# Centring W_in and W_out once on the chip, and a prologue that uses four PSUM banks

## The chip, the cores and the metric

One core of a Trainium2 chip runs the whole program. The metric is the device time of one execution in microseconds, the median of three runs. The core has five engines that run side by side and hand work over by semaphores: TensorE (PE) multiplies matrices into PSUM, VectorE (DVE) and ScalarE (ACT) work from SBUF and PSUM, GpSimd (POOL) from SBUF alone, and SyncE (SP) issues transfers. Each engine takes its instructions strictly in the order in which they are written.

## What is computed

One Mamba block and one mixture-of-experts block with low-rank experts, each between two layernorms with a residual, on x of 16 sequences x 512 positions x 256 features, in float32:

```
def _layernorm(x, axis=-1, eps=1e-05):
    m = jnp.mean(x, axis=axis, keepdims=True)
    v = jnp.var(x, axis=axis, keepdims=True)
    return (x - m) / jnp.sqrt(v + eps)

xz = x @ W_in.T
xc, z = jnp.split(xz, 2, axis=-1)          # 512 and 512 channels
xc = silu(conv1d_causal(xc, conv_w, 4 taps) + conv_b)
dBC = xc @ W_x.T                           # 64 | 16 | 16
delta = jax.nn.softplus(dBC[..., :64] @ W_dt.T + b_dt)
A = -jnp.exp(A_log)                        # 16 states per channel
deltaA = jnp.exp(delta[..., None] * A)
BX = delta[..., None] * Bm[:, :, None, :] * xc[..., None]
hs = scan over positions of h = deltaA * h + BX
y = jnp.einsum('bldn,bln->bld', hs, Cm) + Dp * xc
out = y * jax.nn.silu(z) @ W_out.T

x = x + _layernorm(_L0_attn_ref(_layernorm(x), ...))
x = x + _layernorm(_L0_ffn_ref(_layernorm(x), ...))
```

## The kernel before

`mamba_phase` and `ffn_phase` write one instruction stream for each engine. The change touches the Mamba phase alone.

**Tiles.** A sequence is 512 positions in four blocks of 128 (index j). The 512 inner channels are four chunks of 128 (index c or i), the 256 features two chunks (index e or k). `xs` holds the sequence's input with positions on partitions, `xn_t` its normalised transpose. `w_in` is kept as [feature, 2 chunks, 1024 outputs], `w_out` as [channel, 4 chunks, 256 features].

**One sequence.** For each of 16 states n: GpSimd makes `v` (the step times x, times B of this state; L390), TensorE transposes it into the four banks `bx_ps` (L752), ScalarE makes the decay `da` (L538), VectorE scans (L677, one instruction for each of four channel chunks, 64 a sequence), TensorE transposes the result into `ht_ps`, and VectorE (L663) or ScalarE (L556) multiplies by C and adds up into `y_acc` or `part`. GpSimd also issues DMAs (L377) that add `part` to `part_sum`.

**The pieces of other sequences.** Beside the scans of sequence m run the tail of m-1, the norm and residual of m-2, the preparation of m+1 and the statistics of m+2. Each is cut into pieces with a number q from 0 to 63 (66 at most); the tables `X_IN`, `GATE`, `CONV`, `SILU`, `NORM`, `NORM2` and so on say at which q a piece stands in its engine's stream, and q = 4n + i is the place of the scan beside it. The norm of x (L346, tile `xs`) and that of the block's output (L362, tile `o`) are each four GpSimd instructions with two vectors of scalars, mean and root: `NORM` puts the first at 53, 55, 57, 62, `NORM2` the second at 5 to 8. After `NORM2` come the residual (L367), at q = 11 to 15 the gate (L355), at 16 to 28 the twelve additions of the convolution (L330), and at 28 ScalarE's SiLU (L469), which waits for all twelve. The convolution's taps come from ScalarE (L457, L459), which reads the input product from the one bank `side[:, 0]`.

**The loop.** `over_tiles` writes the first two and the last two sequences out and loops over the twelve between.

**The prologue.** Before the first scan the same pieces run for sequence 0 alone, `prep(0, 0, q)`, with exceptions for it: the input products take `side[:, 0]` and `side[:, 1]` in turn (`x_bank`), VectorE convolves straight from the bank (`first_conv`, L701), adds up the step and makes u (`first_delta`, L707 and L709). ScalarE applies SiLU to all four chunks at once (L469), copies the low-rank step (`dt_raw`, L477), and makes softplus in four instructions for each chunk (L496 to L502). All products that follow the SiLU share the two banks of `side`. VectorE also makes the statistics and the norm of sequence 1 there (`norm(1, q)`, `normalise(1)`), with mean and root.

## Time and profile before

| | before |
|---|---|
| median of three runs | 3107.53 us (3107.19 to 3108.05) |
| the profiled execution | 3105.57 us, its span 3103.8 us |
| TensorE busy | 2886.4 us (93%) |
| VectorE busy | 2593.0 us (84%) |
| ScalarE busy | 2023.0 us (65%) |
| GpSimd busy | 1980.8 us (64%) |
| first scan starts | 65.74 us after the span's start |
| last scan of the Mamba part | about 1805 us |

A row of the trace gives the start in microseconds from the span's start, the duration, engine, line, operation, what it writes and reads, and in brackets how long the engine stood idle before it and what ended that. A matrix product in float32 is two TensorE instructions (passes) for each call in the source. The granted clock (PEclk) is 1.00 for 2.4 GHz and 0.50 for 1.2 GHz.

### The profile page before, as it was taken

The page shows a single profiled execution, that of the slowest core. Times are in us where ns is not written, and L with a number is a line of the kernel's source. Part 1 is how long each engine was busy: PE and PEld are TensorE (multiplying, and loading weights), DVE is VectorE, ACT ScalarE, POOL GpSimd, SP SyncE. Part 2 cuts the span into 40 slices and gives each one's busy share as a digit, 9 for nine tenths or more (in the row PEclk, how much of TensorE's full clock was granted, in tenths as well). Part 3 has the DMA queues.
Part 4 walks back from the last instruction along what each step waited for, and adds up shares of the span by engine and source line. Part 5 has one row for each costly group of instructions (what it writes and reads, how often), then busy time and mean ns, then how long its engine had stood idle before and what let it go on. Part 6 is the DMA issues. An engine that isn't in the chain of part 4 may idle for free.

```text
span 3103.8 us, 51668 instructions
## 1 busy us (share of the span) xinstructions
PE 2886.4 (93%) x17136; PEld 2299.7 (74%) x17136; DVE 2593.0 (84%) x3632; ACT 2023.0 (65%) x3299; POOL 1980.8 (64%) x2049
## 2 busy tenths in 40 slices
PE   7898999999899999999998789999999999999997
PEld 3677777777777777777777677888888888888886
DVE  4999999999999999999999977777777777777765
ACT  5888887888888788888878544444444444444443
POOL 1778788788878878887887545444444444444444
PEclk8999999999999999999999989999999999999999
DMA  1233333423333332333333320000000000000000
GB/s 46 55 69 76 72 72 76 85 59 76 76 77 67 75 83 62 75 75 76 69 69 85 77 90 21 21 21 21 21 21 21 21 21 21 21 21 21 15 14 21
DMA packets 67154, 160.33 MB, mean 52 GB/s; under 512 B 4112, under 2 KB 53520, under 8 KB 54224
## 3 DMA queue, kind: packets, MB, share of 16 engines
q0 software_dynamic: 13680, 99.62, 16.2%
q1 hardware_dynamic: 53216, 57.41, 5.7%
q8 instruction: 145, 2.38, 0.3%
q14 instruction: 113, 0.93, 0.1%
HBM read 40.62 MB, written 16.78 MB: 18 GB/s over the span
## 4 chain that ended last, share of the span: by engine, by line
PE 62%; DVE 15%; issue 9%; POOL 7%; ACT 6%; DVEq 0%; DMA 0%; POOLq 0%; ACTq 0%
PE bx_ps L1637 19%; PE side L747 11%; PE ht_ps L752 8%; PE bx_ps L752 7%; DVE h L677 5%; PE ht_ps L1637 5%; PE side L1641 5%; PE bx_ps L1641 4%; DVE y_acc L663 4%; POOL v L390 3%; POOL xc_zs L330 3%; ACT da L538 2%; PE side L836 2%; POOL work_b L355 1%; DVE f_rw L1476 1%
## 5 line engine op out<-in xcount | busy, mean ns | idle before, releaser
L677 DVE TENSOR_TENSOR_SCAN h<-da,bx_ps 128x512 f32<-128x512 f32 x1024 | 1219.3, 1208 | 102.8 <-PE bx_ps L752 44.4
L390 POOL TENSOR_SCALAR v<-u_t,bc 128x512 f32<-128x512 f32 x1024 | 713.3, 792 | 162.5 <-PE bx_ps L752 102.3
L1247 POOL TENSOR_TENSOR f_aw<-f_a,f_rw_all 128x512 f32<-128x512 f32 x256 | 336.5, 1315 | 668.2 <-DVE f_a L1589 388.1
L752 PE MATMUL ht_ps<-ident,h 128*128 128x128 f32 x4096 | 630.4, 277 | 95.5 <-DVE y_acc L663 68.5
L538 ACT ACTIVATE da<-delta,a_neg 128x512 f32<-128x512 f32 x1024 | 698.9, 718 | 5.3 <-DVE h L677 5.1
L752 PEld LDWEIGHTS bx_ps<-ident,v 128*128 128x128 f32 x4096 | 489.1, 142 | 250.8 <-issue 154.6
L752 PE MATMUL bx_ps<-ident,v 128*128 128x128 f32 x4096 | 626.6, 276 | 22.8 <-POOL v L390 22.3
L752 PEld LDWEIGHTS ht_ps<-ident,h 128*128 128x128 f32 x4096 | 466.2, 142 | 147.8 <-DVE h L677 93.0
L1595 DVE TENSOR_TENSOR f_a_parts<-f_a,f_a_parts 128x512 fp32r<-128x512 f32 x256 | 245.9, 961 | 220.7 <-ACT f_a_parts L1365 220.7
L663 DVE SCALAR_TENSOR_TENSOR y_acc<-ht_ps,bc,y_acc 128x512 f32<-128x512 f32 x512 | 371.6, 726 | 1.6 <-PE ht_ps L752 1.4
L556 ACT ACTIVATE part<-ht_ps,bc 128x512 f32<-128x512 f32 x384 | 262.3, 683 | 123.0 <-PE ht_ps L752 122.9
L1365 ACT ACTIVATE f_a_parts<-f_a 128x512 fp32r<-128x512 f32 x256 | 161.7, 632 | 262.9 <-DVE f_a L1589 137.3
L747 PE MATMUL side<-xn_t,w_in 128*128 128x512 f32 x512 | 269.3, 611 | 38.6 <-ACT xc_zs L459 30.8
L1359 ACT ACTIVATE f_silu<-bx_ps 128x512 f32<-128x512 f32 x256 | 153.1, 598 | 177.8 <-PE bx_ps L1637 100.4
L1589 DVE TENSOR_TENSOR f_a<-f_silu,bx_ps 128x512 f32<-128x512 f32 x256 | 175.0, 684 | 67.2 <-PE bx_ps L1637 47.2
L330 POOL TENSOR_TENSOR xc_zs<-xc_zs,tap 128x511 f32<-128x511 f32 x180 | 208.9, 1169 | 14.1 <-ACT xc_zs L459 8.0
L1249 POOL TENSOR_TENSOR f_aw<-f_aw 128x512 f32<-128x512 f32 x128 | 207.2, 1619 | 10.0
L1349 ACT ACTIVATE f_aw_parts<-f_aw 128x512 fp32r<-128x512 f32 x128 | 80.7, 630 | 199.3 <-POOL f_aw L1249 199.1
L1637 PE MATMUL ht_ps<-f_a_parts,f_a 128*128 128x512 f32 x768 | 207.9, 406 | 2.2 <-DVE f_a_parts L1595 2.2
L1641 PEld LDWEIGHTS side<-f_w_down,f_aw_parts 128*128 128x128 f32 x1536 | 200.5, 190 | 12.1 <-DVE f_aw_parts L1576 1.3
L1637 PE MATMUL bx_ps<-f_x_t,f_w_up 128*128 128x512 f32 x768 | 208.3, 406 | 0.3 <-ACT f_silu L1359 0.3
L1641 PE MATMUL side<-f_w_down,f_aw_parts 128*128 128x256 f32 x1536 | 203.4, 282 | 0.9 <-DVE f_aw_parts L1576 0.9
(192 smaller groups left out, 4654.7 us busy)
## 6 DMA issues: line engine op xcount, KB each, us to landing
part_sum<-part POOLq DMA_DIRECT2D x95, 1024.0 KB, 7.0
xs<-in_x SPq DMA_DIRECT2D x16, 512.0 KB, 8.2
xr<-in_x SPq DMA_DIRECT2D x16, 512.0 KB, 3.9
x_between<-xr SPq DMA_DIRECT2D x16, 512.0 KB, 2.9
f_xg<-x_between SPq DMA_DIRECT2D x16, 512.0 KB, 3.9
f_xr<-x_between SPq DMA_DIRECT2D x16, 512.0 KB, 4.9
out<-f_o SPq DMA_DIRECT2D x16, 512.0 KB, 2.9
w_in<-in_w_in SPq DMA_DIRECT2D x1, 1024.0 KB, 5.8
```

Source lines behind the costliest of these rows:

```text
L330: nc.gpsimd.tensor_tensor(xc[:, par, c, back:T], xc[:, par, c, back:T], tap[:, c % 2, TAPS - 1 - back, 0:T - back], ALU.add).then_inc(conv ...
L390: nc.gpsimd.tensor_scalar(v[:, n % 2, j], u_t[:, par, j], bc[:, par, j, n:n + 1], 1.0, ALU.mult, ALU.mult).then_inc(v_ready, 1)
L538: nc.scalar.activation(da[:, n % 2, i], delta[:, par, i], ACT.Exp, scale=a_neg[:, i, n:n + 1])\
L556: nc.scalar.activation(to, ht_ps[i % 2], ACT.Copy, scale=scale).then_inc(part_ready, 1)
L663: nc.vector.scalar_tensor_tensor(y_acc[:, i], ht_ps[i % 2], scale, y_acc[:, i], ALU.mult, ALU.add).then_inc(y_done, 1)
L677: nc.vector.tensor_tensor_scan(h[:, n % 2, i], da[:, n % 2, i], bx_ps[i][:, :], 0.0, ALU.mult, ALU.add).then_inc(scan_done, 1)
L747: return nc.tensor.matmul(out, lhs, rhs, start=start, stop=stop)
L752: last = nc.tensor.transpose(out[:, i * P:(i + 1) * P], b, ident[:, :])
L1247: nc.gpsimd.tensor_tensor(aw[:, k], a[:, k], rw_all[par][:, k], ALU.mult).then_inc(aw_step, 1)
L1595: nc.vector.tensor_tensor(a_parts[:, k, 1], a[:, k], a_parts[:, k, 0].bitcast(F32), ALU.subtract).then_inc(al_ready, 1)
L1637: return nc.tensor.matmul(out_, lhs, rhs, start=start, stop=stop)
L1641: return nc.tensor.matmul(out_, lhs, rhs, start=start, stop=True, skip_group_check=True)
```

## The change

**The weights lose their mean.** Once in the prologue the mean over the 256 features is subtracted from each output column of `w_in` and from each row of `w_out`. A product with the centred `w_in` doesn't change when a constant is added to all features of x, and the product with the centred `w_out` has mean zero, so both norms need only the root from then on. The mean of `w_in` is over partitions: TensorE multiplies by a tile of 1/256 (`means`, kept in `y_acc`) and VectorE subtracts the result; for `w_out` VectorE takes statistics and subtracts. Sequence 0 and the norm of sequence 1 on VectorE still take the mean off; `w_out` is centred ahead of the first convolution, `w_in` just before the first scan.

**The two norms on GpSimd** become one multiplication by the root, with the constant 1.0 as second operand.

**The prologue** is written out for each engine. The input products of the four chunks go to the four banks `bx_ps`, so do the step products; SiLU runs on each chunk; the z products go to `ht_ps` and are copied by VectorE; u is transposed into both banks of `side` in turn. TensorE also does transposes of `ident` that nobody reads (`keep_warm`): 48 before x is normalised, six after its transposes and after each of the first three step products, eight at two later places.

```diff
@@ semaphores and places @@
+    means = y_acc[:, 0, 0:P]
+    wo_stats = y_acc[:, 1, 0:6 * DC].rearrange("p (c k) -> p c k", c=DC)
+    wo_mv = y_acc[:, 2, 0:2 * DC].rearrange("p (c k) -> p c k", c=DC)
@@ GpSimd @@
-                nc.gpsimd.tensor_scalar(xs[:, j], xs[:, j], mv[:, j, 0:1], rstd[:, j:j + 1],
-                                        ALU.subtract, ALU.mult).then_inc(xn_done, 1)
+                nc.gpsimd.tensor_scalar(xs[:, j], xs[:, j], rstd[:, j:j + 1], 1.0,
+                                        ALU.mult, ALU.mult).then_inc(xn_done, 1)
...
-                nc.gpsimd.tensor_scalar(o[:, j], o[:, j], mv2[:, j, 0:1], rstd2[:, j:j + 1],
-                                        ALU.subtract, ALU.mult).then_inc(yn_done, 1)
+                nc.gpsimd.tensor_scalar(o[:, j], o[:, j], rstd2[:, j:j + 1], 1.0,
+                                        ALU.mult, ALU.mult).then_inc(yn_done, 1)
...
+        nc.gpsimd.memset(means[:, :], 1.0 / DM).then_inc(means_ready, 1)
@@ ScalarE @@
+        def first_conv(c):
+            act.wait_ge(xin_done, c + 1)
+            nc.scalar.activation(xc[:, 0, c], bx_ps[c][:, :], ACT.Identity, bias=conv_b[:, c:c + 1],
+                                 scale=conv_w[:, c, TAPS - 1:TAPS]).then_inc(tap_ready, 1)
+        def first_silu(c):
+            act.wait_ge(conv_step, (TAPS - 1) * (c + 1))
+            nc.scalar.activation(xc[:, 0, c], xc[:, 0, c], ACT.Silu).then_inc(xc_ready, 1)
...
+        first_conv(0)
+        first_conv(1)
+        first_silu(0)
+        first_conv(2)
+        first_silu(1)
+        first_conv(3)
+        first_silu(2)
+        first_silu(3)
+        nc.scalar.preload_act_table_set("natural_log_exp_and_others")
+        norm(1, RSTD)
+        act.wait_ge(dtr_done, 1)
+        nc.scalar.activation(dt_raw[:, :], side[0:DTR, 0], ACT.Copy).then_inc(dt_raw_ready, 1)
+        first_softplus(0)
+        first_softplus(1)
...
+        first_u_copy(0)
+        first_softplus(2)
+        first_u_copy(1)
+        first_softplus(3)
+        first_u_copy(2)
@@ VectorE @@
         for c in range(DC):
+            nc.vector.bn_stats(wo_stats[:, c], w_out[:, c]).then_inc(wo_step, 1)
+        for c in range(DC):
+            dve.wait_ge(wo_step, c + 1)
+            nc.vector.bn_aggr(wo_mv[:, c], wo_stats[:, c]).then_inc(wo_step, 1)
+        for c in range(DC):
+            dve.wait_ge(wo_step, DC + c + 1)
+            nc.vector.tensor_scalar(w_out[:, c], w_out[:, c], wo_mv[:, c, 0:1], None, ALU.subtract).then_inc(w_out_centred, 1)
+        for c in range(DC):
             first_conv(c)
...
+        for half in range(2):
+            dve.wait_ge(w_in_mean, half + 1)
+            for e in range(MC):
+                cols = slice(half * DI, (half + 1) * DI)
+                nc.vector.tensor_tensor(w_in[:, e, cols], w_in[:, e, cols], ht_ps[half], ALU.subtract).then_inc(w_in_centred, 1)
@@ TensorE @@
+        def keep_warm(bank, count):
+            for _ in range(count):
+                nc.tensor.transpose(bank[:, 0:P], ident[:, :], ident[:, :])
+        def first_inputs():
+            pe.wait_ge(ident_ready, 4)
+            keep_warm(ht_ps[1], 48)
+            pe.wait_ge(xn_done, TT)
+            for k in range(MC):
+                flip(side[:, k], [xs[:, j, k * P:(k + 1) * P] for j in range(TT)]).then_inc(xn_tp, 1)
+            keep_warm(ht_ps[1], 6)
+            pe.wait_ge(loaded, ALL_LOADED)
+            pe.wait_ge(xn_t_ready, MC)
+            for c in range(DC):
+                for e in range(MC):
+                    last = mm(bx_ps[c][:, :], w_in[:, e, c * P:(c + 1) * P], xn_t[:, e], e == 0, e == MC - 1)
+                last.then_inc(xin_done, 1)
...
+            pe.wait_ge(z_raw_ready, DC)
+            pe.wait_ge(means_ready, 1)
+            for half in range(2):
+                for e in range(MC):
+                    last = mm(ht_ps[half], means[:, :], w_in[:, e, half * DI:(half + 1) * DI], e == 0, e == MC - 1)
+                last.then_inc(w_in_mean, 1)
```

TensorE in the prologue, from the second of the four step products (`dt_raw,w_dt`) to the first transposes of `v`, before:

```order
L747 MATMUL side<-dt_raw,w_dt 128x512
L747 MATMUL side<-w_x,xc_zs 128x32 x8
L747 MATMUL side<-dt_raw,w_dt 128x512
L752 MATMUL side<-ident,work_b 128x128 x8
L747 MATMUL side<-xn_t,w_in 128x512 x2
L752 MATMUL side<-ident,work_b 128x128 x4
L747 MATMUL side<-xn_t,w_in 128x512 x2
L752 MATMUL side<-ident,work_b 128x128 x4
L747 MATMUL side<-xn_t,w_in 128x512 x4
L752 MATMUL bx_ps<-ident,v 128x128 x8
```

and in the changed kernel, from all four of them on:

```order
L807 MATMUL bx_ps<-dt_raw,w_dt 128x512 x4
L807 MATMUL side<-w_x,xc_zs 128x32 x12
L812 MATMUL side<-ident,work_b 128x128 x4
L807 MATMUL ht_ps<-xn_t,w_in 128x512 x4
L812 MATMUL side<-ident,work_b 128x128 x4
L807 MATMUL ht_ps<-xn_t,w_in 128x512 x2
L953 MATMUL bx_ps<-ident 128x128 x8
L812 MATMUL side<-ident,work_b 128x128 x4
L807 MATMUL ht_ps<-xn_t,w_in 128x512 x2
L953 MATMUL bx_ps<-ident 128x128 x8
L812 MATMUL side<-ident,work_b 128x128 x4
L807 MATMUL ht_ps<-w_in,y_acc 128x512 x4
```

The step products now stand together in four banks, the small B/C products behind them; `keep_warm` (L953) and the means of `w_in` (the last row) are new.

VectorE in the prologue, from the norm of x to the first chunk's convolution, before:

```order
L693 TENSOR_SCALAR xs<-xs,mv,rstd 128x256 x4
L716 TENSOR_SCALAR a_neg<-a_neg 128x64
L701 SCALAR_TENSOR_TENSOR xc_zs<-side,conv_w,xc_zs 128x511
L701 SCALAR_TENSOR_TENSOR xc_zs<-side,conv_w,xc_zs 128x510
L701 SCALAR_TENSOR_TENSOR xc_zs<-side,conv_w,xc_zs 128x509
```

and after:

```order
L730 TENSOR_SCALAR xs<-xs,mv,rstd 128x256 x4
L757 TENSOR_SCALAR a_neg<-a_neg 128x64
L759 BN_STATS y_acc<-w_out 128x6 x4
L762 BN_AGGR y_acc<-y_acc 128x2 x4
L765 TENSOR_SCALAR w_out<-w_out,y_acc 128x256 x4
L738 SCALAR_TENSOR_TENSOR xc_zs<-bx_ps,conv_w,xc_zs 128x511
```

The centring of `w_out` has come between; further on, four copies of z and the four subtractions from `w_in` stand behind the steps, ahead of the first scan.

GpSimd beside the scans keeps its order; only what the norms read has changed. Around `NORM2`, before:

```order
L362 TENSOR_SCALAR o<-o,mv,rstd 128x256 x3
L390 TENSOR_SCALAR v<-u_t,bc 128x512 x4
L362 TENSOR_SCALAR o<-o,mv,rstd 128x256
L367 TENSOR_TENSOR xr<-o,xr 128x1024
L355 TENSOR_TENSOR work_b<-work_a,xc_zs 128x512
L390 TENSOR_SCALAR v<-u_t,bc 128x512 x4
L355 TENSOR_TENSOR work_b<-work_a,xc_zs 128x512 x3
```

and after:

```order
L354 TENSOR_SCALAR o<-o,rstd 128x256 x3
L382 TENSOR_SCALAR v<-u_t,bc 128x512 x4
L354 TENSOR_SCALAR o<-o,rstd 128x256
L359 TENSOR_TENSOR xr<-o,xr 128x1024
L347 TENSOR_TENSOR work_b<-work_a,xc_zs 128x512
```

The mean is no longer an operand of the norm; nothing has moved.

## Rows read from the trace of the kernel before

**Rows 1.** Stretch, length; busy PE, PEld, DVE, ACT, POOL; clock, DMA, GB/s.

```profile
276.03:1685.86 1409.83, 1293.00 (x8840) 1017.38 (x8840) 1327.34 (x1554) 1174.41 (x1898) 1148.77 (x1335) 1.00 0.34 73
```

**Rows 2.** The chain of waits up to 66 us, shares by line.

```profile
by line: PE side L747 55.3%; DVE xc_zs L701 6.9%; PE side L752 6.2%; DMA xs<-in_x 5.7%; issue 4.1%; ACT xc_zs L469 2.9%; ACT xc_zs L466 2.8%; ACT xc_zs L459 2.4%; DVE stats L623 2.1%; DVE xs L693 2.1%; ACT da L538 2.0%; DVE mv L630 1.1%; AC
```

**Rows 3.** The same columns for four stretches of the prologue.

```profile
28.02:34.85 6.83, 5.75 (x7) 1.67 (x8) 2.70 (x10) 2.82 (x4) 0.00 (x0) 0.50 0.00 0
34.85:38.26 3.41, 2.73 (x12) 1.23 (x10) 0.00 (x0) 1.42 (x3) 0.00 (x0) 1.00 0.00 0
38.26:55.33 17.07, 15.86 (x43) 9.35 (x43) 5.03 (x8) 10.43 (x18) 0.00 (x0) 0.50 0.00 0
55.33:66.00 10.67, 9.21 (x38) 4.86 (x38) 0.77 (x2) 4.32 (x8) 5.36 (x8) 1.00 0.00 0
```

**Rows 4.** TensorE's timeline in the prologue: start, duration, operation, count.

```profile
37.32 1.08 PE L747 MATMUL side<-w_x,xc_zs 128*128 128x32 f32 x8
44.66 3.62 PE L747 MATMUL side<-w_x,xc_zs 128*128 128x32 f32 x16
48.21 2.07 PE L747 MATMUL side<-dt_raw,w_dt 64*128 64x512 f32 x2
56.99 1.96 PE L747 MATMUL side<-xn_t,w_in 128*128 128x512 f32 x4 [0.34 <-ACT xc_zs L466]
```

**Rows 5.** VectorE's groups up to 66 us: busy, mean ns, idle before.

```profile
L701 DVE SCALAR_TENSOR_TENSOR xc_zs<-side,conv_w,xc_zs 128x511 f32<-128x511 f32 (+2 forms) x12 | 9.0, 748 | 5.7 <-ACT xc_zs L459 5.4
L623 DVE BATCH_NORM_STATS2 stats<-xs 128x6 f32<-128x256 f32 x8 | 3.3, 413 | 4.6 <-DMA xs<-in_x 4.6
L707 DVE TENSOR_TENSOR delta<-work_b,work_a 128x512 f32<-128x512 f32 x4 | 2.8, 693 | 17.8 <-ACT work_a L502 17.8
L693 DVE TENSOR_SCALAR xs<-xs,mv,rstd 128x256 f32<-128x256 f32 x8 | 2.8, 408 | 1.8 <-ACT rstd L438 1.8
```

**Rows 6.** The prologue's timeline, ScalarE and VectorE.

```profile
35.63 0.59 ACT L477 ACTIVATE dt_raw<-side 64x512 f32<-64x512 f32 x1 [4.73 <-PE side L747]
37.43 0.69 ACT L496 ACTIVATE work_a<-side,b_dt 128x512 f32<-128x512 f32 x1 [1.21 <-PE side L747]
39.24 0.72 ACT L502 ACTIVATE work_a<-work_a,one 128x512 f32<-128x512 f32 x1
65.74 12.40 DVE L677 TENSOR_TENSOR_SCAN h<-da,bx_ps 128x512 f32<-128x512 f32 x11 [9.90 <-ACT da L538]
```

**Rows 7.** Columns of rows 1, around a stretch of transposes alone.

```profile
932.56:935.97 3.41, 1.59 (x13) 1.18 (x12) 3.41 (x4) 3.00 (x5) 3.41 (x6) 1.00 0.79 193
935.97:939.38 3.41, 3.41 (x18) 3.41 (x17) 1.77 (x3) 0.14 (x2) 3.33 (x4) 0.50 0.01 2
939.38:945.00 5.62, 5.34 (x49) 5.14 (x48) 4.94 (x7) 3.76 (x7) 5.62 (x7) 1.00 0.45 100
```

**Rows 8.** GpSimd's groups over the whole span: busy, mean ns, idle before.

```profile
L390 POOL TENSOR_SCALAR v<-u_t,bc 128x512 f32<-128x512 f32 x1024 | 713.3, 792 | 162.5 <-PE bx_ps L752 102.3 <-ACT u_t L510 58.7
L362 POOL TENSOR_SCALAR o<-o,mv,rstd 128x256 f32<-128x256 f32 x64 | 83.5, 1441 | 0.6 <-ACT rstd L530 0.6
L346 POOL TENSOR_SCALAR xs<-xs,mv,rstd 128x256 f32<-128x256 f32 x56 | 71.3, 1275 | 0.0
```

**Rows 9.** GpSimd's timeline at NORM2 in one sequence.

```profile
1040.55 3.86 POOL L362 TENSOR_SCALAR o<-o,mv,rstd 128x256 f32<-128x256 f32 x3
```

**Rows 10.** GpSimd and ScalarE, end of that sequence's convolution.

```profile
1075.70 3.48 POOL L330 TENSOR_TENSOR xc_zs<-xc_zs,tap 128x509 f32<-128x509 f32 x3
1075.76 0.79 ACT L459 ACTIVATE xc_zs<-side,conv_b,conv_w 128x512 f32<-128x512 f32 x1
1082.46 1.33 POOL L330 TENSOR_TENSOR xc_zs<-xc_zs,tap 128x509 f32<-128x509 f32 x1
1083.82 1.92 ACT L469 ACTIVATE xc_zs<-xc_zs 128x2048 f32<-128x2048 f32 x1 [0.73 <-POOL xc_zs L330]
```

**Rows 11.** Waits in the third to fifteenth sequence: total us, times, longest.

```profile
ACT xc_zs L469 <- POOL xc_zs L330: 10.1, 13, 1.2
```

135 lines of the change are left out of this document (98 added, 37 removed).

## The prediction, made before the changed kernel was run

> **What bounds the kernel now.** I read the profile in this order: engine times of the long middle, the chain of waits ahead of the first scan, the stretches of that part with their granted clock, then single instructions.
>
> The kernel has three parts: a prologue that makes the first sequence's operands with no scan beside it, sixteen sequences of 64 scans each, and the expert part. In the middle (13 sequences, 1409.83 us, 108.4 us each) VectorE is busy 1327 us, that is 94%; TensorE shows 1293, ScalarE 1174, GpSimd only 1149 [rows 1]. So VectorE sets the pace of the sequences, and GpSimd has 20 us of slack in each: its time is worth something only where VectorE ends up waiting for it.
>
> The prologue is different. The first scan starts at 65.74 [rows 6], and over half of the chain that leads to it is TensorE writing `side` [rows 2]: eight input products, then the step products, small B/C products, transposes and z products, all through two banks. The granted clock says why it is dear. From 28.02 to 34.85 and from 38.26 to 55.33 TensorE runs at half of its speed (1.2 GHz), 23.9 us in all; from 55.33 it has 2.4 GHz [rows 3]. A pass of 512 columns steps at 0.43 us there (four in 1.96, with about 0.24 of tail) and at 0.85 us at 1.2 GHz (two in 2.07) [rows 4]. The B/C products of 32 columns step at 0.22 (16 in 3.62) and 0.11 (8 in 1.08) [rows 4]; transposes at 0.19 to 0.21 (18 in 3.41) and 0.109 (49 in 5.34) [rows 7].
>
> **The change, part one: the prologue.** Up to the normalised x nothing is different; the transposes of x are due at 9.5. TensorE now starts with 48 idle transposes once `ident` is there, at about 1.9. If the clock rises after some 5 us of them, 23 take 4.9 us and 25 take 2.7, and they end at 9.5: no delay. Then eight transposes and two copies, to 11.3. The weights arrive at about 11.5, with no row that is earlier to be had, so the input products start there, 16 passes of 0.43 to 18.4, one bank each and with no wait between them. Before, they waited for banks.
>
> VectorE now puts the centring of `w_out` ahead of the convolution: four statistics (0.41 each), four aggregates, four subtractions (0.41, pipelined to about 0.35; the nearest row is `xs<-xs,mv,rstd` on the same shape) [rows 5], together 3.4 us from 12.0 to 15.4. The first channel's product is ready for it at 14.2, so 1.2 us of the 3.4 are on the path. Then twelve convolution steps, 9.0 us of busy time [rows 5] and about 9.4 with the seams: to 24.8. ScalarE's SiLU is now one channel at a time, so only the last (0.55) follows instead of 1.9 for all four; one channel's step product follows that, and it is over at 26.5. VectorE's norm of sequence 1 (2.7 us) and its root on ScalarE end at 28.1 and stand ahead of the copy of `dt_raw` (0.59): done at 28.7, where the row has 35.63 + 0.59 = 36.2 [rows 6]. That is 7.5 us won so far, by the bank waits, by SiLU in pieces and by the clock.
>
> From 28.8 on TensorE has, in this order: 8 passes for the steps, 24 small B/C products, 16 transposes of u with 16 z passes and 16 idle transposes between, and 8 new passes for the means of `w_in`. At 2.4 GHz that is 32 x 0.43 + 24 x 0.11 + 32 x 0.109 = 20.0 us, end at 48.8. ScalarE's four softplus groups take 2.53 each (37.43 to 39.24 + 0.72) [rows 6] and, with copies, end at 42; they lie beside TensorE's work. After the last mean VectorE subtracts from `w_in`: two of the four 128x512 operations can only start then, 0.69 each by the nearest row of that shape [rows 5], 1.5 with the handover. First scan at 50.3, which is 15.4 earlier. The GpSimd product v and the decays are ready by then (u is copied out about 4 us before the means end; four v take 2.7).
>
> All of that at 1.2 GHz would take 20.0 more: first scan at 70.3. Where between? Before, the clock fell after TensorE had stood idle from 23.9 to 29.1, rose after a dense stretch, and fell again when it did little but two step passes and small products [rows 3]. In the new order TensorE has only the last channel's product and small products between 25 and 28.8, so I expect the fall there; and once more during the 24 small products. The dense z passes should bring it back each time. I take 10 us of the stretch at 1.2 GHz, half of it lost: 5.2 with handovers. First scan at 55.5: **10.2 us earlier**; the ends are 15.4 and, all at 1.2, minus 4.6.
>
> A rule speaks against the 48 idle transposes. The row first: between 935.97 and 939.38 TensorE did nothing but transposes (18, busy 3.41 of 3.41) at 1.2 GHz, and right after it had 2.4 [rows 7]. The Trainium skill (TensorE: Matmul & The Clock Gate, Part 4: PE-mode transpose) says that transposes don't count as TensorE work for the full clock in the same way. By that rule the 48 would stay at 1.2 GHz and be of no use; by the row they do raise it. The row is of this kernel and I go by it; the rule's outcome is the first rival.
>
> **Part two: the two norms on GpSimd.** `o<-o,mv,rstd` takes 1.44 us (64 times), `xs<-xs,mv,rstd` 1.28 (56 times), for 256 columns; `v<-u_t,bc` with one vector and the constant 1.0, the form that the norms now get, takes 0.79 for 512 (0.67 where nothing disturbs it) [rows 8]. So the new ones should take about 0.4; if the cost is not in the second vector, they stay at 1.3. That is 0.9 to 1.0 us eight times a sequence, 7.7 us of GpSimd, 115 us in all. Almost all of it is slack. The `xs` ones stand before a DMA that waits for ScalarE anyway. The `o` ones (three in 3.86 us [rows 9]) let v, the residual and the gate come 3 us earlier in that sequence, but the convolution that follows has to wait for its taps: ScalarE delivers the last channel's at 1075.76 + 0.79 = 1076.55, and GpSimd began that channel's first addition at about 1076.85 in its group of three from 1075.70 [rows 10]. So the end of the convolution at 1082.46 + 1.33 can move by 0.3, and with it the SiLU at 1083.82. That SiLU waited 10.1 us for GpSimd in 13 sequences, 0.78 each [rows 11], the most that can be won. I take 0.2 for each of 15, as some of it ends in another wait: **3 us**; bounds 0 and 11.7. A loss isn't in it: queues and semaphores keep their order, so an earlier norm makes nothing later. What rides along: three semaphore waits that are met once, and `means` and statistics that live in `y_acc` before anybody uses it, nothing.
>
> **Sum.** The profiled execution took 3105.57 (span 3103.8); the median of the runs is 3107.53, and I take the savings from that: 3107.5 - 10.2 - 3 = **3094.3 us**.
>
> **Rivals.** (a) Idle transposes don't raise the clock: 48 x 0.21 = 10.3 end at 12.2, flips and copies at 15.0, six more idle ones, first channel's product (3.4 at 1.2) ready at 19.9 instead of 14.2; the convolution starts there and not at 15.4, 4.5 later. 3107.5 - 5.7 - 3 = 3098.8. For it: the rule; against it: rows 7. (b) GpSimd's time is worth all of ScalarE's wait: 3107.5 - 10.2 - 11.7 = 3085.6. For it: the chain of waits runs through GpSimd in about half of the sequences; against it: the tap at 1076.55. (c) Slower than before: from 28.8 on the clock stays at 1.2 through TensorE's longer list (8 passes and 16 transposes more than before). First scan at 70.3, 3107.5 + 4.6 - 3 = 3109.1. It decides from the point where 15.4 of the 20 us are lost, that is with three quarters of the work at 1.2. For it: 17 us in one piece at 1.2 before [rows 3]; against it: there the step passes were alone between small products, now eight stand together, as do the z passes. (d) The norms stay at 1.3 us on GpSimd, and the change doesn't do what it says there: 3107.5 - 10.2 = 3097.3.
>
> **Chances.** Forecast 0.55 (its own range 3089 to 3099), (a) 0.13, (b) 0.14, (c) 0.08, (d) 0.05, something else 0.05. The range leaves out (c) and the outer parts of the rest: 3082 to 3103. A measurement can tell about 0.2% from no change, 6.2 us: faster needs less than 3101.3. All of (b) and (d), nearly all of the forecast and most of (a) lie there: 0.83. Within 0.2%: 0.13. Slower 0.04, the worse part of (c) and the unknown.
>
> **What would show it.** The first scan's start: 51 to 60 by this. `dt_raw` done at about 29. Granted clock 2.4 GHz at 10, a fall between 26 and 31, a return during the z passes. The idle transposes over by 11. The distance between the first scans of two neighbouring sequences, 108.2 now, smaller by 0 to 0.8. Both norms near 0.4 us on GpSimd, GpSimd's busy time down by some 110 us. I am wrong if the first scan comes after 62, if the sequences take 107 or less, or if the middle gets longer.

## The result

| | before | after |
|---|---|---|
| median | 3107.36 us (3102.26 to 3108.05, 4 runs) | 3084.72 us (3081.82 to 3089.21, 4 runs) |
| profiled execution, its span | 3105.57 us, 3103.8 us | 3089.21 us, 3087.2 us |
| first scan | 65.74 | 56.33 |

The ratio is 0.9935, with an interval of 0.9922 to 0.9948: 22.6 us faster by the medians and 20.2 by the ratio, where 13.2 were forecast. The interval doesn't reach 1, so the gain is clear of chance; it is under 1%. The time lies in the range of 3082 to 3103, and outside the likeliest case's own range of 3089 to 3099. The profiled execution of the changed kernel is the slowest of its four, so its trace shows only 16.6 us of the gain.

The page of the changed kernel has this for its engines (busy time, share of the span, instructions):

```profile
PE 2890.9 (94%) x17232; PEld 2308.7 (75%) x17232; DVE 2598.2 (84%) x3652; ACT 2025.1 (66%) x3298; POOL 1893.3 (61%) x2050
```

GpSimd is busy for 87.5 us less; the others change by at most 5.2 us. The stretches that answer to [rows 3] and [rows 1], in the same columns:

```profile
16.21:29.62 13.41, 12.26 (x46) 5.54 (x45) 11.42 (x23) 8.40 (x13) 0.00 (x0) 1.00 0.01 2
29.62:43.27 13.65, 13.65 (x38) 8.53 (x37) 2.77 (x4) 7.86 (x14) 0.00 (x0) 0.50 0.00 0
43.27:56.33 13.06, 12.87 (x59) 7.58 (x58) 7.66 (x13) 9.10 (x15) 3.81 (x6) 1.00 0.00 0
266.07:1672.78 1406.71, 1290.90 (x8840) 1015.69 (x8840) 1327.27 (x1553) 1176.79 (x1898) 1076.09 (x1335) 1.00 0.34 74
```

One fall to 1.2 GHz is left before the first scan, of 13.65 us, where there were two with 23.9 together. The thirteen sequences of the middle take 3.1 us less, with VectorE as busy as before. TensorE's timeline of the prologue, start and duration first, answers to [rows 4]:

```profile
1.66 7.42 PE L953 MATMUL ht_ps<-ident 128*128 128x128 f32 x48 [1.66 <-POOL ident L404]
9.57 1.09 PE L812 MATMUL side<-ident,xs 128*128 128x128 f32 x8 [0.48 <-DVE xs L730]
...
12.35 7.13 PE L807 MATMUL bx_ps<-xn_t,w_in 128*128 128x512 f32 x16 [1.03 <-DMA w_out<-in_w_out]
...
28.14 5.77 PE L807 MATMUL bx_ps<-dt_raw,w_dt 64*128 64x512 f32 x8 [0.93 <-ACT dt_raw L622]
33.83 5.33 PE L807 MATMUL side<-w_x,xc_zs 128*128 128x32 f32 x24
...
39.86 5.30 PE L807 MATMUL ht_ps<-xn_t,w_in 128*128 128x512 f32 x8
...
51.05 0.60 PE L812 MATMUL side<-ident,work_b 128*128 128x128 f32 x4
51.49 3.60 PE L807 MATMUL ht_ps<-w_in,y_acc 128*128 128x512 f32 x8
55.28 1.09 PE L812 MATMUL bx_ps<-ident,v 128*128 128x128 f32 x8 [0.19 <-POOL v L382]
```

The 48 idle transposes are out of the way when x is ready; the input products step at 0.43 us without a gap; the 24 small products step at 0.22, which is 1.2 GHz. The last rows show two chains that run side by side behind the transpose of the fourth chunk of u at 51.05. On one, u is copied, GpSimd makes `v`, and the transposes of `v` start at 55.28, for which TensorE waited for GpSimd and not for the means of `w_in`. On the other, the means are over at 55.09 and VectorE subtracts them.

ScalarE, VectorE and GpSimd of the same stretch, the rows that answer to [rows 6]:

```profile
27.51 0.58 ACT L622 ACTIVATE dt_raw<-side 64x512 f32<-64x512 f32 x1
```

```profile
15.42 8.99 DVE L738 SCALAR_TENSOR_TENSOR xc_zs<-bx_ps,conv_w,xc_zs 128x511 f32<-128x511 f32 x12
...
53.41 1.28 DVE L783 TENSOR_TENSOR w_in<-w_in,ht_ps 128x512 f32<-128x512 f32 x2 [2.09 <-PE ht_ps L807]
55.12 1.29 DVE L783 TENSOR_TENSOR w_in<-w_in,ht_ps 128x512 f32<-128x512 f32 x2 [0.43 <-PE ht_ps L807]
56.33 2.33 DVE L714 TENSOR_TENSOR_SCAN h<-da,bx_ps 128x512 f32<-128x512 f32 x2
```

```profile
52.52 5.38 POOL L382 TENSOR_SCALAR v<-u_t,bc 128x512 f32<-128x512 f32 x8 [50.92 <-ACT u_t L600]
```

The first scan has no idle time in front of it: it starts as VectorE's last subtraction from `w_in` ends. That subtraction is what comes last, by a little. From the fourth transpose of u to the first scan it is 5.27 or 5.28 us in eight traces that have the subtraction there (the six with this prologue, no_48_idle and w_out_centred_late), and 5.00 or 5.01 in the two that don't and have no fall of the clock at that place (means_in_gaps, means_in_gaps_dt_first). In no_idle_at_all it is 6.14, since the means start later there, behind the copies of z. So the 3.6 us of means and the subtraction cost 0.27 us together; behind them stands `v`.

GpSimd's two norms over the whole span (busy, mean ns, idle before), against [rows 8]:

```profile
L354 POOL TENSOR_SCALAR o<-o,rstd 128x256 f32<-128x256 f32 x64 | 36.2, 703 | 0.6 <-ACT rstd L523 0.6
L338 POOL TENSOR_SCALAR xs<-xs,rstd 128x256 f32<-128x256 f32 x56 | 29.7, 538 | 0.0
```

Each norm is 0.74 us shorter (1441 to 703, 1275 to 538). The waits of the middle (total us, times, longest), against [rows 11]:

```profile
POOL xc_zs L322 <- ACT xc_zs L452: 35.3, 38, 2.0
...
ACT xc_zs L462 <- POOL xc_zs L322: 8.0, 13, 0.9
```

SiLU's wait for GpSimd has gone from 10.1 to 8.0 us. GpSimd is busy for 72.7 us less in these thirteen sequences, and waits that much longer: 35.3 us for ScalarE's taps (2.0 before), and 154.8 us for `part` from ScalarE (121.6 before).

### Where the time went

Start times of scans cut each trace into four parts. The last column lists the stretches at 1.2 GHz ahead of the first scan.

| trace | first scan | on to the first scan of the 16th sequence | on to the last scan | the rest | span | at 1.2 GHz |
|---|---|---|---|---|---|---|
| before | 65.74 | 1620.12 | 118.99 | 1298.9 | 3103.8 | 6.8 + 17.1 |
| after | 56.33 | 1616.46 | 116.62 | 1297.8 | 3087.2 | 13.7 |
| change_again | 51.73 | 1615.08 | 114.87 | 1299.3 | 3081.0 | 3.4 |
| norms_alone | 65.99 | 1618.37 | 116.93 | 1298.1 | 3099.4 | 6.8 + 17.1 |
| prologue_alone | 51.10 | 1618.28 | 117.65 | 1301.8 | 3088.8 | 3.4 |
| two_vectors_mult | 55.45 | 1614.64 | 115.61 | 1300.0 | 3085.7 | 13.7 |
| o_norm_only | 54.41 | 1614.70 | 115.82 | 1297.3 | 3082.2 | 10.2 |
| norms_of_8_columns | 57.23 | 1614.71 | 115.42 | 1297.4 | 3084.7 | 17.1 |
| no_48_idle | 52.63 | 1614.73 | 116.69 | 1296.4 | 3080.5 | 3.4 |
| no_idle_at_all | 58.64 | 1614.89 | 115.90 | 1297.1 | 3086.5 | 13.7 |
| means_in_gaps | 49.24 | 1615.97 | 116.40 | 1296.4 | 3078.0 | 6.8 |
| means_in_gaps_dt_first | 48.05 | 1614.24 | 117.07 | 1299.0 | 3078.3 | 3.4 |
| w_in_not_centred | 55.66 | 1616.19 | 114.63 | 1299.2 | 3085.7 | 13.7, and 6.8 from 53.3 on |
| w_out_centred_late | 50.15 | 1614.78 | 115.25 | 1297.9 | 3078.0 | 3.4 |

The parts that the change doesn't touch vary too: the last one, the expert part, lies between 1296.4 and 1301.8 us, so not every difference between two traces comes from the prologue or the norms.

### The profile page after: what moved, and what is told of

The parts are those of the page before. It is cut to its first block, busy times and chain, and to the rows that moved or that the text cites. A ratio compares the mean times of both kernels' runs of the same rounds, so it can differ in the third digit from the quotient of the medians.

```text
span 3087.2 us, 51879 instructions
## 1 busy us (share of the span) xinstructions
PE 2890.9 (94%) x17232; PEld 2308.7 (75%) x17232; DVE 2598.2 (84%) x3652; ACT 2025.1 (66%) x3298; POOL 1893.3 (61%) x2050
## 4 chain that ended last, share of the span: by engine, by line
PE 65%; DVE 17%; issue 10%; ACT 5%; POOL 1%; DVEq 0%; DMA 0%; ACTq 0%; POOLq 0%
PE bx_ps L1766 19%; PE side L807 11%; PE ht_ps L812 9%; PE bx_ps L812 8%; DVE h L714 6%; PE ht_ps L1766 5%; PE side L1770 5%; DVE y_acc L700 5%; PE bx_ps L1770 4%; PE side L895 2%; ACT da L531 2%; ACT tap L450 1%; DVE f_rw L1605 1%; DVE f_a_parts L1724 1%; DVE f_a L1718 1%
## 5 line engine op out<-in xcount | busy, mean ns | idle before, releaser
L812 PE MATMUL bx_ps<-ident,v 128*128 128x128 f32 x4096 | 626.0, 276 | 18.9 <-POOL v L382 18.7
L807 PE MATMUL side<-xn_t,w_in 128*128 128x512 f32 x480 | 250.0, 602 | 35.6 <-ACT xc_zs L452 31.2
L369 POOL DMA_DIRECT2D part_sum<-part x95 | 83.7, 881 | 198.1 <-ACT part L549 188.2
```

Of the source, the lines that this page charges most:

```text
L807: return nc.tensor.matmul(out, lhs, rhs, start=start, stop=stop)
L812: last = nc.tensor.transpose(out[:, i * P:(i + 1) * P], b, ident[:, :])
```

## The experiments

The theory: the prologue is worth some 10 us and the norms some 3, the norms only by SiLU's wait. The rivals: the norms are worth more than that; the idle transposes decide the prologue; the part that subtracts means costs what it saves.

### The two halves

`change_again` is the changed kernel once more.

> The change itself, once more, beside its two halves. In its profiled execution the first scan came 9.4 us earlier and the whole was 16.6 us shorter, while its median stands 22.6 us below the kernel before. Theory A: the difference of 6 us is chance from one execution to the next, by where the TensorE clock falls, so this run's median is 16 to 23 us below before, and its executions spread over 4 us or more. Rival B: the profiled execution is typical and the saving is 15 to 18 us with little spread.

Measured: 3085.7 us (3083.03 to 3088.08) against 3105.15, ratio 0.9939 (0.9926 to 0.9953). That is 19.5 us by the medians, with 5.05 us between its executions: theory A holds, and rival B, 15 to 18 us with little spread, is out. Its trace has the shorter fall of the clock. TensorE's timeline from the step products on:

```profile
28.48 3.70 PE L807 MATMUL bx_ps<-dt_raw,w_dt 64*128 64x512 f32 x8 [0.93 <-ACT dt_raw L622]
32.11 2.95 PE L807 MATMUL side<-w_x,xc_zs 128*128 128x32 f32 x24
...
35.77 4.79 PE L807 MATMUL ht_ps<-xn_t,w_in 128*128 128x512 f32 x8
...
46.46 0.60 PE L812 MATMUL side<-ident,work_b 128*128 128x128 f32 x4
```

The same list of work takes 3.70 and 2.95 us here where the first trace has 5.77 and 5.33. The code is the same: what differs is where the clock falls and for how long. The span is 6.2 us shorter, 4.6 of them up to the first scan. Six traces share this prologue (after, change_again, prologue_alone, two_vectors_mult, o_norm_only, norms_of_8_columns). Their first scans lie between 51.1 and 57.2, in the order of their time at 1.2 GHz; the mean is 54.4. The two parts of the prologue vary for different reasons. From the start of the input products to the end of the copy of `dt_raw` it is 15.73 us in all six, so what differs up to there is when the last weights arrive (the products start at 11.47 to 12.70). From there to the first scan it is 23.3 us with 3.4 us at 1.2 GHz, 26.6 with 10.2, 28.2 with 13.7 and 29.9 with 17.1: each us at the lower clock costs half a us.

`norms_alone` has the prologue of before, no centring at all, and the two short norms. Left out: the mean isn't taken off by the norms on GpSimd.

```diff
-                nc.gpsimd.tensor_scalar(xs[:, j], xs[:, j], mv[:, j, 0:1], rstd[:, j:j + 1],
-                                        ALU.subtract, ALU.mult).then_inc(xn_done, 1)
+                nc.gpsimd.tensor_scalar(xs[:, j], xs[:, j], rstd[:, j:j + 1], 1.0,
+                                        ALU.mult, ALU.mult).then_inc(xn_done, 1)
...
```

> The kernel before, with the two GpSimd norms as one multiplication by the root and nothing centred; the mean is not taken off, which leaves that part of the computation out. Theory A (the prediction's): GpSimd's time is slack, the norms are worth 0 to 5 us here. Rival B: they are worth all of ScalarE's wait for the convolution and more, 10 us or over. The norms should take 0.4 to 0.7 us each instead of 1.3 to 1.4, and GpSimd's busy time fall by some 90 us in both.

`prologue_alone` is the other half: the changed kernel with the norms of before.

> The changed kernel with the two GpSimd norms as before (mean and root, two vectors). The weights are still centred in the prologue. Theory A: the prologue is three quarters of the gain: 9 to 16 us faster than before, first scan between 51 and 60 us. Rival B: the norms carry half of it or more, and this one is faster by under 9 us.

Measured: norms_alone 3097.2 us, ratio 0.9976 (0.9966 to 0.9986), 7.5 us by the ratio, between the two theories; prologue_alone 3090.84 us, ratio 0.9958 (0.9946 to 0.9971), 13 us, with its first scan at 51.10, as theory A had it. Together 20.5, which is the whole change within its interval, so the halves add up. The prologue's share fits the forecast of 10.2; the norms bring more than the 3. How much more is less certain than it looks: the execution of prologue_alone that was profiled is also its median, and its expert part, where nothing was edited, is the longest of all traces (1301.8).

The traces say where. From before to norms_alone the fifteen sequences up to the last one take 1.75 us less (the common distance between first scans goes from 108.25 to 108.04), and the sixteenth alone 2.06 less. From prologue_alone to the four traces with the short norm of the output on whole tiles (after, change_again, two_vectors_mult, o_norm_only) the two differences are 3.1 and 1.9 in the mean. In the last sequence GpSimd is late itself. VectorE and GpSimd in the sixteenth sequence of the kernel before:

```profile
1702.21 2.33 DVE L677 TENSOR_TENSOR_SCAN h<-da,bx_ps 128x512 f32<-128x512 f32 x2
1705.69 2.33 DVE L677 TENSOR_TENSOR_SCAN h<-da,bx_ps 128x512 f32<-128x512 f32 x2 [1.15 <-PE ht_ps L752]
...
1713.42 1.22 DVE L677 TENSOR_TENSOR_SCAN h<-da,bx_ps 128x512 f32<-128x512 f32 x1 [1.22 <-PE ht_ps L752]
```

```profile
1696.72 1.37 POOL L362 TENSOR_SCALAR o<-o,mv,rstd 128x256 f32<-128x256 f32 x1
1698.17 2.41 POOL L367 TENSOR_TENSOR xr<-o,xr 128x1024 f32<-128x1024 f32 x1
1700.56 1.28 POOL L355 TENSOR_TENSOR work_b<-work_a,xc_zs 128x512 f32<-128x512 f32 x1
1701.82 2.68 POOL L390 TENSOR_SCALAR v<-u_t,bc 128x512 f32<-128x512 f32 x4
```

and the same place in norms_alone:

```profile
1701.66 4.55 DVE L677 TENSOR_TENSOR_SCAN h<-da,bx_ps 128x512 f32<-128x512 f32 x4
```

```profile
1697.71 2.71 POOL L390 TENSOR_SCALAR v<-u_t,bc 128x512 f32<-128x512 f32 x4
```

Before, the four `v` start 0.39 us ahead of VectorE's scans (1701.82 against 1702.21), and VectorE stands idle twice, 1.15 and 1.22 us, for TensorE, which transposes `v` and results in one queue. With the short norms the four `v` start 3.95 us ahead, and the four scans run without a gap. Not all of the two waits is the norm's. prologue_alone has the old norms as well, and the same two places in its trace read:

```profile
1689.24 2.33 DVE L714 TENSOR_TENSOR_SCAN h<-da,bx_ps 128x512 f32<-128x512 f32 x2 [1.18 <-PE ht_ps L812]
...
1696.08 1.22 DVE L714 TENSOR_TENSOR_SCAN h<-da,bx_ps 128x512 f32<-128x512 f32 x1 [0.33 <-PE ht_ps L812]
```

The first wait is there again, the second is 0.33 and not 1.22. In the kernel before the clock was at 1.2 GHz from 1710.8 to 1714.2, around the second wait, and four transposes took up to 1.11 us where they take 0.60 to 0.66 in prologue_alone, which has no fall there. So some 1.5 us of the two waits repeat with the old norms, and 0.9 us belong to that fall of the clock. I had looked for the price of the norms only in the middle, where GpSimd is held by the convolution's taps; the last sequence prepares no other one and has no taps.

### What the shorter norm is made of, and whether more would pay

`two_vectors_mult` keeps a second vector, a column of ones, in place of the constant.

```diff
-                nc.gpsimd.tensor_scalar(o[:, j], o[:, j], rstd2[:, j:j + 1], 1.0,
+                nc.gpsimd.tensor_scalar(o[:, j], o[:, j], rstd2[:, j:j + 1], one[:, 0:1],
                                         ALU.mult, ALU.mult).then_inc(yn_done, 1)
...
```

> The changed kernel, but each GpSimd norm multiplies by the root and then by a vector of ones instead of the constant 1.0. If the second vector is what the old norm paid for, these take 1.2 us and over, as before. If the subtraction was dear, they take 0.5 to 0.7. The time of the whole should be 0 to 5 us above the change's in the first case, the same in the second.

Measured: 3087.74 us in its one execution, and GpSimd's groups:

```profile
L354 POOL TENSOR_SCALAR o<-o,rstd,one 128x256 f32<-128x256 f32 x64 | 40.2, 754 | 0.6 <-ACT rstd L523 0.6
L338 POOL TENSOR_SCALAR xs<-xs,rstd,one 128x256 f32<-128x256 f32 x56 | 33.6, 604 | 0.0
```

The second vector costs 0.05 to 0.07 us; the other 0.67 to 0.69 of the 0.74 that were saved belong to subtract in place of multiply. The prediction had put it down to the vector.

`o_norm_only` gives the norm of x its subtraction back (the first diff of this section, reversed, for `xs` alone).

> The changed kernel, but the norm of x on GpSimd (tile xs) takes the mean off again; only the norm of the output (tile o) is a single multiplication. The gain of the norms measured so far in the traces is 0.25 us in each ordinary sequence (108.25 to 108.0 between first scans) and 2 us in the sixteenth, from its first to its last scan (118.99 to 116.9). First theory: all of that comes from the norm of the output, because it stands ahead of v, gate and convolution, while the norm of x has a transfer behind it that waits for ScalarE anyway. Then the distances stay at 108.0 and 116.9 and the median at that of the changed kernel, 3085 +- 2. Rival: the norm of x is worth half (ScalarE and TensorE wait for v around it), the distances are 108.12 and 116.9 to 118 and the median is 3087 to 3089.

Measured: 3086.39 us, ratio 0.9944 (0.9929 to 0.9958). Both parts of the sequences stay as short as in the other traces with new norms (1614.70 and 115.82). So what the norms bring comes from the norm of the output; that of x is worth nothing that the traces show. The first theory holds; the median alone, with its interval, could not tell it from its rival.

`norms_of_8_columns` goes further the other way.

```diff
-                nc.gpsimd.tensor_scalar(o[:, j], o[:, j], rstd2[:, j:j + 1], 1.0,
+                nc.gpsimd.tensor_scalar(o[:, j, 0:8], o[:, j, 0:8], rstd2[:, j:j + 1], 1.0,
                                         ALU.mult, ALU.mult).then_inc(yn_done, 1)
...
```

> Left out: both norms on GpSimd multiply only the first 8 of the 256 columns (the rest of x and of the output isn't normalised from sequence 2 on), so GpSimd has some 0.4 to 0.6 us less in each of eight instructions in each sequence, 4 us a sequence, about half of what the change itself took away. First theory, that GpSimd's time is slack except for a short wait: nothing or at most 0.1 us a sequence is gained beyond the change, distances 107.9 to 108.0, median within 2 us of the changed kernel. Rival, that GpSimd's time is worth money all through: half of the gain of the norms once more, 0.12 us a sequence and 1 us in the last, median 3 to 4 us under the changed kernel.

Measured: 3088.06 us, ratio 0.9947 (0.9933 to 0.9962), the same as the change's. GpSimd's groups and the waits of the middle:

```profile
L354 POOL TENSOR_SCALAR o<-o,rstd 128x8 f32<-128x8 f32 x64 | 22.4, 489 | 0.6 <-ACT rstd L523 0.6
...
L338 POOL TENSOR_SCALAR xs<-xs,rstd 128x8 f32<-128x8 f32 x56 | 18.3, 336 | 0.0
```

```profile
POOL xc_zs L322 <- ACT xc_zs L452: 37.0, 39, 2.0
...
ACT xc_zs L462 <- POOL xc_zs L322: 8.0, 13, 0.9
```

GpSimd is busy for 21.7 us less than in the changed kernel in these thirteen sequences, and SiLU's wait stays at 8.0. The time goes into waits: only 1.7 us more for taps (37.0 against 35.3), 10.3 us more for ScalarE's `part` (165.1 against 154.8), the rest for TensorE. The sequences are no shorter than in the other traces with the short norms (1614.71 and 115.42). That SiLU's wait no longer moves fits the tap that the prediction named at 1076.55. The rival that GpSimd's time pays all through has fallen. The row also says why the norms are not at 0.4 us: 8 columns still take 0.49 and 0.34 us against 0.70 and 0.54 for 256, so most of the time is not by columns, and halving the row of `v` with its 512 columns was wrong.

### The idle transposes

`no_48_idle` leaves out the first 48.

```diff
             pe.wait_ge(ident_ready, 4)
-            keep_warm(ht_ps[1], 48)
```

> The changed kernel without the 48 idle transposes at the start. Theory A (they raise the clock): TensorE is at 1.2 GHz for the transposes of x and the first input products, as in the kernel before, the first chunk's convolution starts 2 to 3 us later than the 15.4 of the change, and the first scan is later by that, 53 to 60. Rival B (transposes don't raise the clock): the 48 did nothing, and the first scan stays where it was or comes earlier, 51 to 56, with input products at the same speed as in the change.

Measured: 3085.04 us, ratio 0.9935 (0.992 to 0.995), no different from the change. TensorE and VectorE:

```profile
9.56 1.94 PE L812 MATMUL side<-ident,xs 128*128 128x128 f32 x8 [9.56 <-DVE xs L730]
...
12.57 8.39 PE L807 MATMUL bx_ps<-xn_t,w_in 128*128 128x512 f32 x16
```

```profile
16.67 3.76 DVE L738 SCALAR_TENSOR_TENSOR xc_zs<-bx_ps,conv_w,xc_zs 128x511 f32<-128x511 f32 x5 [1.47 <-ACT xc_zs L582]
```

Without the 48 the eight transposes take 1.94 us instead of 1.09 and the input products 8.39 instead of 7.13, so the 48 do raise the clock. That fells the mechanism of rival (a). The rule of the Trainium skill that stood against them (TensorE: Matmul & The Clock Gate, Part 4: PE-mode transpose), that transposes don't count as TensorE work for the full clock in the same way, does not agree with these rows; the times that the section gives are for bf16, and these are float32. The evidence is the durations: the granted clock of the profile reads 1.00 from 1.6 to 16 us in both traces, also where eight transposes took 1.94 us, so that column can't be used there. But the convolution, which VectorE bounds, starts only 1.25 us later (16.67 against 15.42), less than the 2 to 3 of theory A, and whether the clock falls for 3.4 or 13.7 us afterwards weighs more than that: this trace had 3.4 and its first scan at 52.63, ahead of the 53 to 60 that theory A had. The 48 do what they are meant to do and are worth nothing that four executions can tell.

`no_idle_at_all` makes `keep_warm` empty.

> The changed kernel with none of its 88 idle transposes. Theory A: TensorE stands idle between the step products and the clock falls to 1.2 GHz earlier and for longer; the first scan comes at 56 to 62, and the gain over the kernel before shrinks to 8 to 14 us. Rival B: the idle transposes before u (16, 1.7 us) lie on the path themselves and cost what they give, and this one is within 2 us of the change.

Measured: 3090.87 us, ratio 0.9955 (0.994 to 0.997), 6.2 us above no_48_idle by the ratios. TensorE:

```profile
12.32 9.86 PE L807 MATMUL bx_ps<-xn_t,w_in 128*128 128x512 f32 x16 [0.78 <-ACT xn_t L608]
...
30.47 6.20 PE L807 MATMUL bx_ps<-dt_raw,w_dt 64*128 64x512 f32 x8 [0.93 <-ACT dt_raw L622]
```

Without any of them the input products take 9.86 us, the step products begin 1.1 us later than in no_48_idle (30.47 against 29.38) and run into a fall of 13.7 us. The first scan at 58.64 and the gain, 14 us by the ratio, are as theory A had them. The short groups between real products are the ones that may pay; the intervals of the two kernels overlap, and falls of 3.4 and of 13.7 us were both seen in one prologue, so this is likely and not shown.

### The centring

`w_in_not_centred` leaves out the means of `w_in` and their subtraction, so the later inputs carry their mean into the product.

```diff
...
-            pe.wait_ge(means_ready, 1)
-            for half in range(2):
-                for e in range(MC):
-                    last = mm(ht_ps[half], means[:, :], w_in[:, e, half * DI:(half + 1) * DI], e == 0, e == MC - 1)
-                last.then_inc(w_in_mean, 1)
```

> Left out: the eight passes for the means of w_in and the four subtractions from it, so the inputs of sequences 2 to 15 have their mean carried into the product. It measures what the centring of w_in costs where it stands, at the end of TensorE's list ahead of the first scan. First theory: the means (3.6 us) hold up the transposes of v, which stand behind them, so the first scan comes 3 to 3.8 us earlier (48 to 49 where the clock falls once for 3.4 us, 52.5 where it falls for 13.7), until v from GpSimd is what comes last; median 3 to 4 us under the changed kernel, 3081.5. Rival: the decays on ScalarE or v hold the scan anyway, and under 1.5 us is gained, 3083.5 or more.

Measured: 3092.24 us (3087.84 to 3095.56), ratio 0.9962 (0.9947 to 0.9977): less work, and if anything slower. Both theories expected a gain. TensorE and GpSimd at the end of the prologue, and the clock right after (columns of [rows 1]):

```profile
50.13 0.60 PE L807 MATMUL side<-ident,work_b 128*128 128x128 f32 x4
54.44 1.94 PE L807 MATMUL bx_ps<-ident,v 128*128 128x128 f32 x8 [3.70 <-POOL v L382]
```

```profile
51.60 5.36 POOL L382 TENSOR_SCALAR v<-u_t,bc 128x512 f32<-128x512 f32 x8 [49.99 <-ACT u_t L600]
```

```profile
53.25:60.08 6.83, 5.64 (x27) 5.67 (x28) 3.74 (x4) 3.62 (x6) 3.79 (x7) 0.51 0.00 1
```

From the fourth transpose of u to the first of `v` it is 4.31 us, against 4.23 in the changed kernel (51.05 to 55.28). The means stood beside that, not on it: u is copied, GpSimd makes four `v` at 0.67, then TensorE goes on. Without the means TensorE stands idle for 3.70 us and runs at 1.2 GHz for 6.8 us from 53.25 on, at the start of the sequences. None of the nine traces that have the means there has a fall at that place. So the means of `w_in` seem to act as idle transposes that are of use; one trace without them is all that says so, and the interval overlaps that of the changed kernel (0.9926 to 0.9953). The trace is of the quickest of four executions; that the others, 1.8 to 7.7 us slower, have a longer fall at the same place is my guess, since two of them have a lower mean clock (0.989 against 0.991), and no row shows it.

`w_out_centred_late` moves the centring of `w_out` behind the norm of sequence 1.

> The changed kernel with the centring of w_out (3.1 us on VectorE) moved from ahead of the first convolution to behind the norm of sequence 1. First theory: the convolution is bound by VectorE and starts when the first input product is ready, 1.2 us earlier than now; VectorE has time behind the norm while ScalarE makes softplus, so the low-rank step is copied 1.2 us earlier and the first scan comes 1.2 us earlier: median 1.2 under the changed kernel, 3083.8. Rival: what comes last ahead of the first scan is set by the granted clock on TensorE, whose fall moves with the wait, and nothing or more than 2 us is seen either way.

Measured: 3085.67 us (3080.09 to 3088.1), ratio 0.9944 (0.9927 to 0.9961). VectorE:

```profile
14.17 8.99 DVE L738 SCALAR_TENSOR_TENSOR xc_zs<-bx_ps,conv_w,xc_zs 128x511 f32<-128x511 f32 x12 [2.50 <-ACT xc_zs L582]
```

The convolution starts 1.25 us before that of the first trace (15.42), which looks like the 1.2 that were worked out, and is not: the input products start at 11.37 here and at 12.35 there, because the weights came earlier. From the start of the products to the convolution it is 2.80 us here and 3.07 or 3.08 in the six traces of the changed prologue; and means_in_gaps_dt_first, which centres `w_out` ahead of the convolution and has its products at 11.37 too, starts the convolution at 14.20 against 14.17. So the centring of `w_out` costs 0.3 us or less where it stands, and the first theory of this run is wrong in its size. The first scan at 50.15 is 0.95 and 1.58 us before the two traces of the changed prologue with the same fall; 0.68 and 1.33 of that are the weights.

### A better place for the means

If the means are beside a chain of u and `v`, what lengthens the prologue is what stands ahead of that chain's last link. `means_in_gaps` puts the passes of the means where the short idle groups were, the subtraction right behind the norm of sequence 1, the second transpose of u ahead of the z products, and drops the two groups of eight.

```diff
                 last = mm(side[0:DTR, 0], w_x[:, c, 0:DTR], xc[:, 0, c], c == 0, c == DC - 1)
-                if c < DC - 1:
-                    keep_warm(ht_ps[1], 6)
-            last.then_inc(dtr_done, 1)
-            first_bc(0)
+                if c == DC - 1:
+                    last.then_inc(dtr_done, 1)
+                    first_bc(0)
+                half, e = divmod(c, MC)
...
+                last = mm(ht_ps[half], means[:, :], w_in[:, e, half * DI:(half + 1) * DI], e == 0, e == MC - 1)
...
             first_u(0)
+            first_u(1)
+            pe.wait_ge(w_in_centred, 2 * MC)
             first_z(0)
             first_z(1)
-            first_u(1)
+            first_u(2)
             first_z(2)
-            keep_warm(bx_ps[0], 8)
-            first_u(2)
+            first_u(3)
             first_z(3)
-            keep_warm(bx_ps[0], 8)
-            first_u(3)
...
```

> The changed kernel with the means of w_in made in the gaps between the four chunks' step products (where idle transposes stood), the subtraction by VectorE before the softplus sums, both early u transposes ahead of z, the other idle transposes gone. What the change puts at the end of the prologue (means 3.6 us, handover and last subtraction 1.5) leaves the path, and ScalarE no longer waits for the second u. Theory A: TensorE's list after dt_raw bounds the first scan, so it comes at 46 to 51, 4 to 8 us ahead of the change. Rival B: the small B/C products and a clock of 1.2 GHz bound it anyhow, first scan 51 to 55, nothing won in the median.

`means_in_gaps_dt_first` also lets ScalarE copy `dt_raw` before the root of sequence 1.

> As means_in_gaps, with ScalarE copying dt_raw before it makes the root of sequence 1, which it waits for. dt_raw should be ready 1.0 to 1.4 us earlier. If ScalarE's chain from dt_raw on bounds the first scan, that comes 1 us before means_in_gaps; if TensorE's list does, it also does, since that starts with dt_raw; if VectorE's later norm is what counts, nothing.

Measured: 3079.8 us, ratio 0.9917 (0.99 to 0.9933), and 3080.52 us, ratio 0.9919 (0.9905 to 0.9934). By the ratios both are 5 to 7 us under the changed kernel (0.9939 and 0.9935 in its two measurements), with intervals that just overlap; they are the quickest kernels of this study. The first scans, at 49.24 and 48.05, are where theory A had them. In means_in_gaps_dt_first TensorE and VectorE show:

```profile
43.05 0.60 PE L812 MATMUL side<-ident,work_b 128*128 128x128 f32 x4
...
47.26 1.09 PE L812 MATMUL bx_ps<-ident,v 128*128 128x128 f32 x8 [1.89 <-POOL v L382]
```

```profile
28.03 2.48 DVE L775 TENSOR_TENSOR w_in<-w_in,ht_ps 128x512 f32<-128x512 f32 x4
...
48.05 2.33 DVE L714 TENSOR_TENSOR_SCAN h<-da,bx_ps 128x512 f32<-128x512 f32 x2 [1.95 <-ACT da L531]
```

The fourth transpose of u is at 43.05, 3.41 earlier than in change_again with the same fall, and the 4.2 us to `v` are unchanged. Of the 3.41, 0.95 come ahead of the step products (27.53 against 28.48), where the weights were 1.33 us earlier. The other 2.46 are TensorE's list from the step products on: the sixteen idle transposes that are gone account for 1.7 of them (16 x 0.109, an estimate), the new order for the rest. The subtraction takes 2.48 us and sits in time that VectorE spent waiting; that it no longer stands ahead of the first scan is worth 0.27. So the gain lies more in what was dropped ahead of the last u than in the move of the means, and the traces show some 2.7 of the 5 to 7 us.

The order of `dt_raw` makes no difference that the times show, for a reason that the three cases of its expectation leave out: `dt_raw` is copied 0.81 us earlier (26.27 against 27.08), but TensorE is busy with the passes of the means up to 27.6 in both kernels, and the step products start at 27.53 against 27.61.

## Why the prediction was right, and where it was off

**The prologue up to `dt_raw`: right in its sum, by two errors that cancel in part.** Done at 28.09 against 28.7. The idle transposes ended at 9.08 (9.5), the convolution began at 15.42 (15.4), the full clock was there at 9.57. But the input products started at 12.35 and not at 11.5, and that delay goes through to `dt_raw` in full, since the centring of `w_out` waits for the same weights and 15.73 us follow in all six traces. The steps after the weights were put 1.5 us too long (17.2 us). The largest part is the 1.2 us of the centring of `w_out` on the path; it is 0.3 or less. In two_vectors_mult, with its products from 11.47 on, as assumed, `dt_raw` was there at 27.20.

**The list of TensorE: right, with the price of the means too high.** I took 10 us at 1.2 GHz and a first scan at 55.5; the profiled execution has 13.7 and 56.33, the mean of six is 54.4, which is 11.5 us earlier than the 65.9 of the two old prologues. The 21.6 us from `dt_raw` to the first scan that I had for the full clock are also what the six traces give when half of their time at 1.2 GHz is taken off (21.4 to 21.6, an estimate). How long the clock falls was a guess, and that the six traces have 10.2 us in the mean is luck: single ones had 3.4 to 17.1. The fall came at 29.6, inside the 26 to 31 named; over the six it came between 27.4 and 34.8, in two of them after 31. That the subtraction ends the prologue is right, but the transposes of `v` were done only 0.3 us before it: u was copied 2.8 us before the end of the means and not 4. So the 3.5 us of means in the sum were worth 0.27 to whoever leaves them out.

The reading of the clock before has one slip: it fell at 28.02 [rows 3], within the idle stretch from 23.9 to 29.1 and not after it.

**The norms: the term that was mis-sized.** Forecast 3 us. By the ratio of norms_alone it is 7.5 (4.3 to 10.6), by the sequences of the traces 3.8 to 5.0. The 0.2 for each of fifteen sequences is what the traces show (0.12 to 0.20 on average; SiLU's wait fell from 10.1 to 8.0 us in thirteen, 0.16 each). What the sum missed is the sixteenth, with 1.9 to 2.1 us; of the 2.1, between before and norms_alone, 0.9 can be the clock. The step that failed is "from one sequence to all": the last one has no convolution behind the norm. Rival (b), all of ScalarE's wait, has the nearer time (3085.6) and the wrong mechanism: the wait is still there. Rival (d) is out by the rows of 703 and 538 ns. GpSimd's busy time fell by 87.5 us and not 110, since the norms take 0.54 and 0.70 us and not 0.4.

**What neither term holds.** 3094.3 - 3084.7 leaves 9.6 us. Part of it is the start of the sum: I started from 3107.5, the median of three executions, and beside the experiments the kernel before has medians of 3105.15, 3105.23 and 3103.24 (12, 7 and 7 executions), 2.3 to 4.3 us lower. By the ratios, which compare executions of one session, the change is worth 20.2 and 18.9 us against 13.2, so 6 to 7 are left. Of these the norms are 1 to 4.5, the prologue's mean 1.3. A fall of the clock at 936 us in the middle of the kernel before [rows 7], which lengthens one distance to 110.3 us from 108.6, is in before and norms_alone and in none of the six traces with the new prologue: 1.7 us. means_in_gaps has such a fall at 917, so it isn't bound to the old prologue, and whether the change has a part in it stays open. Together that is 4 to 7.5 us. No more than this can be assigned, with 5.8 and 7.4 us between the executions of each kernel.

**Rival (a)** had the convolution at 19.9; it began at 15.42. **Rival (c)** didn't happen: its nearest case is norms_of_8_columns, with 17.1 us at 1.2 GHz as before, and its first scan is still 8.5 us ahead of before, at 57.23. All of that was won ahead of `dt_raw` (27.30 against 36.22); from there on it took 29.9 us against 29.5 before.
